# A graph layer on one core: TensorE's end moved into both branches, the last block halved

**Trace summary.** One profiled execution on the slowest core, in us unless ns is written; L12 is line 12 of the kernel. 1 busy time (PEld: TensorE's weight loads), 2 busy tenths in 40 slices (PEclk: granted clock), 3 DMA queues, 4 the chain that ended last, 5 costly groups with the idle time before them and its releaser, 6 DMA issues.

```text
span 209.9 us, 9725 instructions
## 1 busy us (share of the span) xinstructions
PE 187.5 (89%) x3679; PEld 148.6 (71%) x3679; DVE 139.8 (67%) x489; ACT 81.0 (39%) x224; POOL 71.5 (34%) x61
## 2 busy tenths in 40 slices
PE   6787957699899999999999999999995998999950
PEld 1486857659578695959779695978875444998950
DVE  1968675468296876869497784869573157576782
ACT  2000230620625316071524408062432055899951
POOL 8600134413342414444242424444155100054450
PEclk9999999999999999999999999999999699999997
DMA  5999999967969899897989989897932000023333
GB/s 130 342 340 379 343 373 355 327 183 238 372 197 387 298 324 378 274 371 256 388 266 389 332 273 380 283 384 222 387 127 98 3 0 0 3 102 132 118 139 121
DMA packets 34116, 52.52 MB, mean 250 GB/s; under 512 B 1742, under 2 KB 29256, under 8 KB 34096
## 3 DMA queue, kind: packets, MB, share of 16 engines
q1 hardware_dynamic: 33222, 51.72, 71.6%
q10 hardware_dynamic: 874, 0.55, 0.9%
HBM read 49.07 MB, written 3.20 MB: 249 GB/s over the span
## 4 chain that ended last, share of the span: by engine, by line
PE 72%; issue 8%; DVE 6%; ACT 3%; DMA 3%; DVEq 1%; SPq 0%; ACTq 0%
PE seg L586 43%; PE ps_h L614 11%; PE ps_h L619 9%; PE seg L739 7%; DMA xT<-in_xt 3%; ACT ring L523 2%; DVE ring L1055 1%; ACT ring L531 1%; DVE inv_rows L890 1%; DVE stats L896 1%; DVE dloc L773 0%; DVE acc L914 0%; PE seg L619 0%; DVE y L1051 0%; PE seg L716 0%
## 5 line engine op out<-in xcount | busy, mean ns | idle before, releaser
L586 PEld LDWEIGHTS seg<-onehot,ring 128*64 128x64 f32 (+1 forms) x3328 | 101.4, 125 | 17.5 <-issue 15.0
L586 PE MATMUL seg<-onehot,ring 128*64 128x66 f32 (+1 forms) x3328 | 105.4, 224 | 7.5 <-issue 6.6
L914 DVE TENSOR_TENSOR acc<-acc,seg 97x40 f32 x208 | 39.8, 191 | 26.1 <-PE seg L586 21.4
L459 ACT ACTIVATE x_junk<-x_blk 128x128 f32<-128x128 f32 x48 | 14.2, 297 | 91.8 <-DMA x_blk<-in_x 69.9
L791 DVE TENSOR_TENSOR onehot<-ps_ft,dloc 128x640 f32<-128x640 f32 (+1 forms) x60 | 40.4, 704 | 1.5 <-issue 1.5
L402 POOL TENSOR_TENSOR x_mid<-x_blk,x_mean 128x512 f32<-128x512 f32 x12 | 12.5, 1041 | 67.7 <-ACT x_junk L459 67.7
L414 POOL TENSOR_TENSOR meanT<-acc,inv_rows 96x512 f32<-96x512 f32 x11 | 23.6, 2145 | 32.8 <-DVE inv_rows L890 28.2
L614 PE MATMUL ps_h<-xT,w1x 128*128 128x512 f32 x44 | 23.4, 657 | 3.1 <-issue 2.6
L739 PE MATMUL seg<-w2c,ring 128*128 128x128 f32 (+1 forms) x196 | 24.3, 280 | 0.9 <-DVE ring L1044 0.7
L739 PEld LDWEIGHTS seg<-w2c,ring 128*128 128x128 f32 (+1 forms) x196 | 22.6, 191 | 2.8 <-issue 2.7
L466 ACT ACTIVATE hT<-ps_h,hb 128x512 f32 (+1 forms) x23 | 15.8, 688 | 22.4 <-PE ps_h L619 22.4
(11 more groups left out here) (103 smaller groups left out, 91.3 us busy)
## 6 DMA issues: line engine op xcount, KB each, us to landing
ring<-in_edge SPq DMA_DIRECT2D x37, 776.0 KB, 6.4
ring<-in_edge SPq DMA_DIRECT2D x12, 970.0 KB, 6.7
x_blk<-in_x SPq DMA_DIRECT2D x12, 256.0 KB, 4.7
out<-xc SPq DMA_DIRECT2D x12, 256.0 KB, 2.0
xT<-in_xt SPq DMA_DIRECT2D x11, 256.0 KB, 5.0
D<-in_dst_rows SPq DMA_DIRECT2D x1, 416.0 KB
dcols<-in_dst_cols SPq DMA_DIRECT2D x1, 374.0 KB, 7.5
xT_end<-in_xt SPq DMA_DIRECT2D x1, 309.0 KB
```

The lines of the kernel that those rows point to most:

```text
L586: ins = pe.matmul(seg[BANKS[j]][a:z, 0:WM], ring_s[j][s][:, a:z], streamed, start=s == 0, stop=s == SLOTS - 1)
L914: ins = dve.tensor_tensor(window, window, seg[BANKS[j]][0:R, 0:W], ALU.add)
```

**Timings so far.**

| | before |
|---|---|
| median of 3 runs | 211.95 us (210.81 to 212.1) |
| the profiled execution | 211.9 us, its span 209.9 us |
| TensorE matmul, busy | 187.5 us, 89% |
| TensorE weight load | 148.6 us, 71% |
| VectorE | 139.8 us, 67% |
| ScalarE | 81.0 us, 39% |
| GpSimd | 71.5 us, 34% |
| chain that ended last | PE 72%, issue 8%, DVE 6%, ACT 3%, DMA 3% |

**Task.**

```python
sums = jax.ops.segment_sum(edge_attr, col, num_segments=n)
cnt = jax.ops.segment_sum(jnp.ones((edge_attr.shape[0], 1), edge_attr.dtype), col, num_segments=n)
e_aggr = sums / jnp.maximum(cnt, 1.0)
h = jnp.concatenate([x, e_aggr, u[batch]], axis=1)   # batch is all zero
h = h @ W1 + b1
mu = jnp.mean(h, axis=0)
var = jnp.mean((h - mu) ** 2, axis=0)
h = (h - mu) * jax.lax.rsqrt(var + BN_EPS) * gamma + beta
h = jax.nn.relu(h)
x = _layernorm(x + h @ W2 + b2, axis=-1)
```

**Patch.** TensorE's instructions behind the two branches (from `d = NB - 1` to the last stage) become a function `end()`, which is written out at the end of the `If` branch and again at the end of the `Else` branch. In it the transposes of the last block's sums stand ahead of the `hidden_x` of the block before. The last stage takes 14 turns in place of 13: turn 11 is the small block, turns 12 and 13 are the halves of block 11. VectorE scales the last half, GpSimd the first; ScalarE scales and stores the small block between its last two roots. The cut diff leaves out the renaming of `b` to `t` in most helpers.

```diff
+LAST_TURNS = [(NB, LAST_N, 0, 1), (NB - 1, P, 0, Q // 2), (NB - 1, P, Q // 2, Q // 2)]
+TURNS = NB - 1 + len(LAST_TURNS)
...
+def turn(t, buf):
+
+    if isinstance(t, int) and t >= NB - 1:
+        return (t, buf) + LAST_TURNS[t - (NB - 1)]
+    return t, buf, t, P, 0, Q
+
+
+def last_stage(eng, do, turns=TURNS):
 
 
     peeled = PEELED
-    for b in range(peeled):
-        do(b, b % YS, P, Q)
-    turns = (NB - peeled) // YS
-    with eng.Fori(0, turns) as i:
+    for t in range(peeled):
+        do(*turn(t, t % YS))
+    rounds = (NB - 1 - peeled) // YS
+    with eng.Fori(0, rounds) as i:
         for k in range(peeled, peeled + YS):
-            do(i * YS + k, k % YS, P, Q)
-    for b in range(peeled + turns * YS, min(blocks, NB)):
-        do(b, b % YS, P, Q)
-    if blocks > NB:
-        do(NB, NB % YS, LAST_N, 1)
-
-
-def lagging(b, buf, lag, do):
-
-    if not isinstance(b, int) or b >= lag:
-        do(b - lag, (buf - lag) % YS, P, Q)
+            do(*turn(i * YS + k, k % YS))
+    for t in range(peeled + rounds * YS, turns):
+        do(*turn(t, t % YS))
+
+
+def lagging(t, buf, lag, do):
+
+    if not isinstance(t, int) or t >= lag:
+        do(*turn(t - lag, (buf - lag) % YS))
 
 
 def flush(lag, do):
 
-    for b in range(NB + 1 - lag, NB):
-        do(b, b % YS, P, Q)
-    do(NB, NB % YS, LAST_N, 1)
+    for t in range(TURNS - lag, TURNS):
+        do(*turn(t, t % YS))
 
 
...
+            def store_part(b, q0, q):
+                sp.dma_start(out_g[:, b, q0:q0 + q, :], xc[:, b * Q + q0:b * Q + q0 + q, :]).then_inc(s_out, 16)
+
             with sp.Fori(0, NB - 1) as b:
 
                 sp.wait_ge(s_yo, b + 1 + YS)
                 store(b)
+            sp.wait_ge(s_yo, NB + YS)
+            store_part(NB - 1, 0, Q // 2)
             sp.wait_ge(s_yo_full, 1)
-            store(NB - 1)
-
-            sp.wait_ge(s_out, 16 * NB)
+            store_part(NB - 1, Q // 2, Q // 2)
+
+            sp.wait_ge(s_out, 16 * (NB + 1))
...
             last_stage(pool, scale, NB - 1)
+            scale(*turn(NB, NB % YS))
...
-            def relu_and_root(b, buf, n, q):
-
-                act.wait_ge(s_y, b + 1)
-
-                for j in range(1 if isinstance(b, int) and b == 0 else 2):
-                    act.activation(rT[buf][:, j, 0:n * q], hT[:, j, ds(b * NPB, n * q)], ACT.Relu,
+            def relu_and_root(t, buf, b, n, q0, q):
+
+                act.wait_ge(s_y, t + 1)
+
+                for j in range(1 if isinstance(t, int) and t == 0 else 2):
+                    act.activation(rT[buf][:, j, 0:n * q], hT[:, j, ds(b * NPB + q0 * P, n * q)], ACT.Relu,
                                    bias=bn_t[:, j:j + 1], scale=bn_s[:, j:j + 1]).then_inc(s_r, 1)
-                lagging(b, buf, LAG_ROOT, root)
-
-            def root(b, buf, n, q):
-
-                if q == Q:
-                    act.wait_ge(s_ys, b + 1 + YS)
+                lagging(t, buf, LAG_ROOT, root)
+
+            def root(t, buf, b, n, q0, q):
+
+                if q > 1:
+                    act.wait_ge(s_ys, t + 1 + YS)
                     act.activation(y_sq[buf][:, 0, :], y[buf][:, 0, :], ACT.Square,
                                    accum_out=ssq[buf][:, 0:1]).then_inc(s_sq0, 1)
-                    act.wait_ge(s_sq0, b + 1)
-                act.wait_ge(s_sq, b + 1)
+                    act.wait_ge(s_sq0, t + 1 if not isinstance(t, int) or t < NB else t)
+                act.wait_ge(s_sq, t + 1)
                 act.activation(ysd[buf][0:n, 0:q], ssq[buf][0:n, 0:q], ACT.Sqrt, bias=eps[0:n, 0:1],
                                scale=1.0 / DX).then_inc(s_ysd, 1)
 
+            def scale_last(t, buf, b, n, q0, q):
+
+                act.wait_ge(s_yrs, t + 1)
+                act.activation(xc[0:n, b * Q, :], y[buf][0:n, 0, :], ACT.Identity,
+                               scale=yrs[buf][0:n, 0:1]).then_inc(s_yo_last, 1)
+                act.wait_ge(s_yo_last, 1)
+                act.dma_start(out[NB * NPB:N, :], xc[0:n, b * Q, :]).then_inc(s_out_last, 16)
+
 
             act.wait_ge(s_bn, 5)
             last_stage(act, relu_and_root)
-            flush(LAG_ROOT, root)
-
-            buf = NB % YS
-            act.wait_ge(s_yrs, NB + 1)
-            act.activation(xc[0:LAST_N, NB * Q, :], y[buf][0:LAST_N, 0, :], ACT.Identity,
-                           scale=yrs[buf][0:LAST_N, 0:1]).then_inc(s_yo_last, 1)
-            act.wait_ge(s_yo_last, 1)
-            act.dma_start(out[NB * NPB:N, :], xc[0:LAST_N, NB * Q, :]).then_inc(s_out_last, 16)
+            root(*turn(TURNS - 2, (TURNS - 2) % YS))
+            scale_last(*turn(NB - 1, (NB - 1) % YS))
+            root(*turn(TURNS - 1, (TURNS - 1) % YS))
 
 
...
+            def second(t, buf, b, n, q0, q):
+
+                pe.wait_ge(s_r, 2 * t + 1)
+                if isinstance(t, int) and t == 0:
+                    pe.wait_ge(s_r0, 1)
+                pe.wait_ge(s_ys, t + 1)
+                for k in range(q):
+                    for j in range(2):
+                        ins = pe.matmul(seg[buf][0:n, k * DX:(k + 1) * DX], rT[buf][:, j, k * n:(k + 1) * n],
+                                        w2c[:, j, :], start=j == 0, stop=j == 1)
+                ins.then_inc(s_y, 1)
+
+            def end():
+
+                d = NB - 1
+                pe.wait_ge(s_final, 1)
+                for k in range(Q):
+                    pe.transpose(ps_nm[:, k * R:(k + 1) * R], acc[:, d * NPB + k:NB * NPB:Q], ident[0:R, 0:R])
+                pe.transpose(ps_nm[0:LAST_N, Q * R:(Q + 1) * R], acc[:, NB * NPB:N], ident[0:R, 0:R]).then_inc(s_nm, 1)
+                pe.wait_ge(s_hbs, 1)
+                pe.wait_ge(s_xT, 16 * d)
+                for j in range(2):
+                    hidden_x(d - 1, j, xT[:, :], ps_h[j])
+                for j in range(2):
+                    hidden_e(d - 1, j, ps_h[j])
+
+                pe.wait_ge(s_mean, 1)
+                for k in range(Q):
+                    ins = pe.transpose(ps_ft[0:F, k * P:(k + 1) * P], mean_nm[:, k, :], ident[:, :])
+                ins.then_inc(s_mT, 1)
+
+                pe.wait_ge(s_mean, 2)
+                pe.transpose(seg[2][0:F, 0:LAST_N], mean_last[0:LAST_N, :], ident[0:LAST_N, 0:LAST_N]).then_inc(s_mTl, 1)
+                pe.wait_ge(s_xl, 32)
+                pe.matmul(seg[3][:, :], w1x[:, 0:P], xT_end[:, 0:NPB], start=True, stop=False)
+
+                pe.wait_ge(s_hs, 2 * d + 1)
+                pe.matmul(ps_h[0][:, :], w1x[:, P:2 * P], xT_end[:, 0:NPB], start=True, stop=False)
+
+                pe.wait_ge(s_mTls, 1)
+                for j in range(2):
+                    pe.matmul(seg[j][:, 0:LAST_N], w1e[:, j * P:(j + 1) * P], meanT_last[:, :], start=False,
+                              stop=True).then_inc(s_h, 1)
+                hidden_e(d, 0, seg[3])
+                hidden_e(d, 1, ps_h[0])
+
+                pe.wait_ge(s_hs, 2 * d + 5)
+                warm_up(18, ps_ft)
+
+                pe.wait_ge(s_w2, 2)
+                last_stage(pe, second)
+
             with pe.If(fl == 0):
...
                 last_hidden_x()
+                end()
...
                 last_hidden_x()
-
-
...
-            pe.wait_ge(s_w2, 2)
-            last_stage(pe, second)
+                end()
 
 
...
+            def finish(t, buf, b, n, q0, q):
+
+                lagging(t, buf, LAG_INV, inverse_sd)
+                dve.wait_ge(s_y, t + 1 + YS)
+                dve.wait_ge(s_yo, t + 1 if not isinstance(t, int) or t < NB + YS - 1 else t)
                 dve.tensor_tensor(y[buf][0:n, 0:q, :], seg[buf][0:n, 0:q * DX].rearrange("p (q f) -> p q f", q=q),
-                                  xc[0:n, ds(b * Q, q), :], ALU.add).then_inc(s_ys, 1)
-                dve.wait_ge(s_ys, b + 1 + YS)
-                for k in range(1 if q == Q else 0, q):
+                                  xc[0:n, ds(b * Q + q0, q), :], ALU.add).then_inc(s_ys, 1)
+                dve.wait_ge(s_ys, t + 1 + YS)
+                for k in range(1 if q > 1 else 0, q):
                     ins = dve.tensor_tensor_reduce(
                         out=y_sq[buf][0:n, k, :], in0=y[buf][0:n, k, :], in1=y[buf][0:n, k, :], scale=1.0,
                         scalar=0.0, op0=ALU.mult, op1=ALU.add, accum_out=ssq[buf][0:n, k:k + 1])
                 ins.then_inc(s_sq, 1)
 
-            def inverse_sd(b, buf, n, q):
-
-                dve.wait_ge(s_ysd, b + 1)
+            def inverse_sd(t, buf, b, n, q0, q):
+
+                dve.wait_ge(s_ysd, t + 1)
                 dve.reciprocal(yrs[buf][0:n, 0:q], ysd[buf][0:n, 0:q]).then_inc(s_yrs, 1)
+
+            def scale_last(t, buf, b, n, q0, q):
+
+                dve.wait_ge(s_yrs, t + 1)
+                dve.tensor_tensor(xc[:, b * Q + q0:b * Q + q0 + q, :], y[buf][:, 0:q, :],
+                                  yrs[buf][:, 0:q].unsqueeze(2).broadcast_to([P, q, DX]), ALU.mult).then_inc(s_yo_full, 1)
 
 
             dve.wait_ge(s_xc, NB + 1)
             last_stage(dve, finish)
-            b, buf = NB - 1, (NB - 1) % YS
```

(41 more changed lines are left out.)

**Estimate beforehand.** TensorE was taken as the limit until the batch norm. From 211.95 us, 4.2 us (2.59 issue, 1.65 clock) and 0.3 us for the tail came off, giving 207.4 us; predicted 207.5 us, range 206.0 to 210.3 us.

**Outcome.** Faster: a run takes 1.7% less time than it did.

The changed kernel takes 207.87 us, the median of 20 runs (206.64 to 210.6); the kernel before, timed beside it, takes 211.59 us (209.75 to 216.1). The ratio is 0.983, with a 95% interval of 0.9801 to 0.9859. The profiled execution took 209.58 us and its span is 207.4 us, so it is one of the longer ones. Medians in this document are of all runs, while ratios and their intervals leave out those in which the chip was disturbed, so the two need not agree.

The account below looks back on a forecast made before the run.

Parts of the forecast that it names:

- The wait of 2.59 us at the jump goes: Leaving the first stage: TensorE's issue at its jump over the long `Else` branch, 2.59 us, is removed.
- 1.65 us more if the clock holds: Behind the first stage: the two products of `hidden_x` take 1.91 us instead of 3.56 us, saving 1.65 us.
- Transposes put first only bring the means forward: At TensorE's end: transposes first only bring VectorE's means forward, out of TensorE's way; no gain counted.
- The extra turn delays TensorE's last product by 0.7 us: Last stage: ScalarE's extra turn, with two more short ReLUs, a square and a root, delays TensorE an estimated 0.7 us.
- The tail gains 0.3 us: Last stage: halved add and squares and an earlier small-block store, against the extra turn's delay, gain 0.3 us.
- strongest way to the other side: Missing code comes as late anyway, idle time and slow clock stay, extra turn costs 0.7 us: 212.6 us; no chance given.

**Why the prediction was right, and where it missed.**

The prediction said 207.5 us, within 206.0 to 210.3 us, with a chance of 0.84 for faster by over 1%. The kernel took 207.87 us, 1.7% less than the 211.59 us of the kernel before.

**The main cause.** At the end of the first stage TensorE jumped over the slow branch, found the code behind it missing, and waited 2.6 us while instructions were loaded; with its clock fallen to the lower level behind that idle time, it then took 3.56 us for two products that take 1.74 us at the full clock, 1.82 us too long. Written out behind the last group, the code is there: from the last product of the first branch to the first one of the last stage it takes 13.72 us, and took 18.14 us, 4.4 us less. With this part of the change alone it was 13.73 us. With the old code behind the branches and only the unused slow branch left out, so that the jump was short, it was 13.70 us. So it is the distance of the jump that costs, not the jump, and not the order of the work behind it. The Trainium skill, "Runtime: NRT & Kernel Launch", section "Instruction fetch mechanics", states that a taken branch to code outside what has been fetched has to wait for a load of it; this case's trace agrees, with two loads of instructions between 160 and 164 us before and none in this stretch after.

**The wait of 2.59 us at the jump goes.** Right; the changed kernel's chain of waits has no time without a cause on TensorE from 161.73 us until the batch norm.

**1.65 us more if the clock holds.** Right in kind, a little small: the two products of `hidden_x` took 1.74 us, not 3.56 us, so it was 1.82 us. The prediction had taken 1.91 us, measured in the first stage, for the pair at full clock. The granted clock stayed at full, 2.4 GHz, where it had been 0.53 of it, close to 1.2 GHz. That the fall hangs on the idle time and not on the jump was shown from both sides. With TensorE made to wait 3.1 us without any jump, the granted clock was 0.57 of full behind it, and the kernel was slower than the one before, by 0.74% (0.19 to 1.28%); with the jump made short it took the jump without idle time, and the pair took 1.74 us. The Trainium skill, "TensorE: Matmul & The Clock Gate", Part 1, has the same two levels and says that activity is what lifts the lower one; the trace agrees, with 1.00 in this stretch of the changed kernel, where TensorE doesn't pause.

**Transposes put first only bring the means forward.** Right, it is worth nothing: 13.70 us with the old order, 13.72 us with the new.

**The extra turn delays TensorE's last product by 0.7 us.** The kind of delay was right and its size was off. Counted from the first product of the last stage, TensorE's last product ended 24.5 us behind it before (202.43 less 177.93) and 26.4 us behind it after (201.21 less 174.83), 1.9 us later; with the new last stage alone it was 26.4 us too. The two waits for the halves' ReLUs are 1.5 us of it. A turn with half a block was not shorter: the ReLUs of the two halves start 2.03 us apart (196.89 and 198.92 us), as those of the last two full blocks did before (196.35 and 198.38 us). Between them ScalarE still has the square and the root of a whole block of two turns before, and for that root it waits 0.42 us on VectorE's sums of squares. The estimate of 0.7 us had named ScalarE's added work alone.

**The tail gains 0.3 us.** This step failed. The stretch from the first product of the last stage to the end grew by 0.6 us, from 31.94 to 32.56 us. It is made of two terms.

The first is the new last stage. With it alone the stretch was 31.55 us, 0.4 us less than before, close to the forecast; but not because the arithmetic ended earlier. That ended 0.9 us later (the last scaling ended 29.4 us behind the first product against 28.5 us), and the end of the span then came 2.2 us behind the end of the last scaling in place of 3.5 us. The traces show which store ended last. In the kernel before it was the small block's, issued last at 206.45 us: its packets ran from 207.5 to 209.1 us, for the most part alone, behind those of the last whole block. With the new last stage alone the small block's store was issued 27.45 us behind the first product in place of 28.52 us, 1.1 us earlier and not the 2 us forecast; its last packet went at 208.0 us, and those of the last half ran from 208.5 to 209.1 us. So the end waited for no small store any more.

The second term the prediction left out. With the end written out in both branches, TensorE has to jump at the very end, from its last product over the slow branch and the second copy of the end. That loads instructions twice, 16 KB each, while the last stores are under way, and stores of 128 KB land 0.8 us later. With the unused slow branch left out of the changed kernel the loads were gone, the stores landed in 1.9 us in place of 2.7 us, and the end of the span came 2.6 us behind the start of the last scaling and not 3.6 us. The change thus moved the missing code from the middle to the end, where it costs about 1.0 us in place of 4.4 us. The prediction had named as its strongest way to the other side that the code would come late at another place, with the idle time and the slow clock, for 212.6 us; the code did come late at another place, but behind TensorE's last product, where TensorE had nothing left to do and only the stores felt it.

In all: 4.4 us less for the code and the clock, 0.4 us less for the new last stage, 1.0 us more for the jump at the end, 3.8 us less from the end of the first stage on, which is what the traces give. The last two terms go together, though: the written-out end with the old last stage already gave 46.3 us from the end of the first stage on, the same as the whole change, so beside it the halves brought nothing. Leaving out the unused slow branch and changing nothing else gave 45.6 us. The prediction had forecast 4.5 us less. That 207.5 us still came so near is in part luck: the gain was 0.8 us less than forecast, but it was taken off a median of three runs, 211.95 us, that lay 0.4 us above that of the twenty.

How a load of instructions slows the stores, by the same DMA engine or otherwise, was not tried. That the two go together was seen in the seven traces: from ScalarE's last store to its last packet it took 3.15 to 3.26 us in the three kernels that load instructions at the end, and 2.64 us or less in the other four. Why the jump at the end cost 1.0 us with the new last stage and 0.6 us with the old one is left open.

**What to carry to other kernels.**

Look for issue on the limiting engine right where an `If` with a long other branch is left: the price is the load of far code plus the slow clock behind the idle time, and it is avoided by writing what follows into the branch that is taken, or by keeping the branch that isn't taken short, which here was the better of the two (45.6 us against 46.3 us from the end of the first stage on). Ask where the jump goes instead, since it still has to be made, and what runs there. A last block in halves shortens what follows the last product, but a further turn costs nearly a whole turn of the last stage, here 1.9 of 2.03 us, though it carries half a block.

**What the runs showed of the hardware.**

Idle time of TensorE costs more than itself: 2.6 us of it cost 1.8 us more (3.56 us for a pair of products in place of 1.74 us), 3.1 us cost 3.1 us more (7.12 us in place of 4.03 us). With the new last stage alone, too, there were 2.6 us of idle time, but the lower clock began only about a microsecond into the work behind it, so that part of `hidden_x` ran at one level and part of `hidden_e` at the other (2.63 and 2.37 us where the full clock gives 1.74 and 1.72 us). The whole stretch was 18.1 us long either way.

Loads of instructions for TensorE go together with slower stores that have nothing to do with them: with such loads at the end 128 KB stores landed in 2.7 us (two kernels) and 256 KB stores in 2.8 to 3.2 us, without them in 1.9 us (two kernels) and 2.0 us. No run moved a load by itself.

VectorE's square of a slice, which takes 0.29 us, took 1.16 us in both kernels where GpSimd had just begun to scale a block. Start, us, engine and instruction in the timeline of the changed kernel, with a square that GpSimd doesn't disturb at the end:

```profile
198.90 1.04 POOL L442 TENSOR_TENSOR xc<-y,yrs 128x512 f32 x1 [0.99 <-DVE yrs L1079]
...
198.93 1.16 DVE L1071 CUSTOM_DVE_ANT_0 ring<-y 106x128 f32<-106x128 f32 x1
...
202.00 0.29 DVE L1071 CUSTOM_DVE_ANT_0 ring<-y 128x128 f32<-128x128 f32 x1
```

It ends 0.15 us behind GpSimd's instruction, and so does the next one beside GpSimd, of 1.03 us. VectorE's add, of which one input is in PSUM, took 0.69 us in the kernel before beside GpSimd's scaling (at 198.24 us) as well as ahead of all of it (at 180.05 us). The Trainium skill, "GPSIMD Engine Reference", section "Specifications", lists the SBUF interfaces as shared with VectorE, with contention where VectorE has two inputs in SBUF; the trace agrees by this coincidence, and no run here took GpSimd's work away to test it.
